# Four engines' step orders rearranged in a two-layer network on one core

## The chip, the cores and the metric

The kernel runs on one NeuronCore of a Trainium2 chip. The metric is the device time of one execution in microseconds (us). The core has four compute engines that run side by side, each through its own list of instructions in order: TensorE (PE in the rows; its weight loads are PEld), VectorE (DVE), ScalarE (ACT) and GpSimd (POOL). SyncE (SP) issues most of the transfers. The engines meet only at semaphores.

## The reference

Two post-norm layers, over 8 batches of 256 tokens with 128 features, all in float32:

```python
x = _layernorm(x + _L0_attn_ref(x, Wq, Wkv, Wo, bo))      # 16 heads of 64, 4 KV heads, rope, full softmax over 256 keys
x = _layernorm(x + _L0_ffn_ref(x, weight, bias))          # x and weight quantised to FP6 (E2M3) in blocks of 32, one 128x128 matmul
x = _layernorm(x + _L1_attn_ref(x, ...))                  # local attention in segments of 64 (8 heads) + attention over the segments' means (4 heads)
x = _layernorm(x + _L1_ffn_ref(x, Wr, br, W1, b1, W2, b2))  # one of 8 experts a token: relu(x W1 + b1) W2 + b2, times its probability
```

Weights and biases come as inputs, and every output row of 8 x 256 x 128 is written.

## The kernel before

The work of one batch is cut into some sixty small steps; a step is one engine's part of one operation. A step is written as a word: its kind, an index, and as many primes as the batch that it works on lies behind the newest one. So `S.2'` are the attention scores of the third pair of heads for the batch before the newest, and `t_QK.0''` belongs to the batch two behind.

Each engine has two lists of such words: PE_ORDER, ACT_ORDER, DVE_ORDER and POOL_ORDER for one turn of the loop, and PE_TAIL, ACT_TAIL, DVE_TAIL and POOL_TAIL for what is left at the end. A function `sweep` runs the loop's list for eight turns (a step whose batch doesn't exist yet is left out), and then the tail's. Turns 3 to 7 of TensorE and ScalarE are a hardware loop; VectorE and GpSimd have all turns written out:

```python
for kind, c, back in steps(order):
    b = (newest, one_back, two_back)[back]
    if b is not None:
        step(b, kind, c)
```

So the order of the words is the order of an engine's instructions, and nothing else sets it. A step waits on semaphores for the steps of other engines that it reads, and for the buffers that it writes to come free.

A batch goes through these steps. In the first attention most steps have eight indices, one for each pair of heads (`max` and `exp` two for each, `K` one for each half of the keys):

- `X` transposes the input (TensorE, L813), `xT` and `xTlo` split it in a high and a low part (ScalarE, VectorE), `K`, `V`, `Q` project it by three matmuls each (TensorE, L796 to L798). `qrt` multiplies by the rope's tables (VectorE, L1454), `qrope` adds the two halves (GpSimd, L705); `krt`, `krope` (L699) and `kd` do the same for the keys, and `Vsb` copies V.
- `S` computes scores (TensorE, L867), `max` their negative maximum (VectorE, L1462), `exp` the exponentials and their sums (ScalarE, L1193), `rsums` the reciprocal sums (VectorE, L1469), `norm` divides by them (GpSimd, L710, on the buffer probs), `Peven` and `Podd` transpose the two halves (TensorE, L881), `PTeven` and `PTodd` copy those (ScalarE, L1201), `O` multiplies by V (TensorE, L895), `oT` copies (ScalarE, L1207).
- `f_Wo` is the output projection (TensorE, L910, 32 matmuls). Then come the first layer norm and the quantised matmul: `f_res` (GpSimd, L685, adds residual and bias), `f_stats` (VectorE, L1393 to L1409; the reciprocal root on GpSimd, L678), `f_norm` (VectorE L1427, GpSimd L685), `f_quant` (VectorE, L1312 to L1330), `f_z` and `f_xd` (GpSimd, L755 and L760), `f_xdT` (TensorE, L791 on xd), `f_F` (TensorE, L920), and `f_stats.1`, `f_norm.1` again for the second norm.
- The steps named `t_` are the second layer for the batch two behind: `t_x2T` (TensorE, L791 on xa), `t_QK` (L931, L932), `t_V`, `t_means`, `t_kL`, `t_SL`, `t_Gp`, `t_SG`, `t_softG`, `t_PL`, `t_OL`, `t_Y3`, `t_x3T`, `t_LG`, `t_pos`, and `t_route`, `t_slot`, `t_scatter` (GpSimd, L732 and L738), which send each token's row to its expert's part of a table in memory.
- The steps named `w.` set weights up (TensorE, ScalarE, VectorE, GpSimd), once, in turn 1; VectorE's are at L1358 among others.
- The steps named `z_` stand in the tail alone: the sorted table's eleven pairs of blocks of 128 rows go through their experts (`z_e` loads the expert's index, `z_T`, `z_up`, `z_hT`, `z_down` on TensorE), through the last layer norm (`z_stats`, `z_norm` on VectorE, `z_rstd` on GpSimd, L744), and out by an indirect transfer that GpSimd issues (`z_out`, L748, two transfers a pair). The last batch isn't sorted; `t_up`, `t_down`, `t_moe` compute all its experts.

Of the kernel before, what the change touches and what calls it, by code (L numbers as in the profile page):

```python
# [83 lines left out]
def constants():  # L84
# [38 lines left out]
    t_QK.0'' Peven.3' O.1' t_V.0'' S.5' Podd.3' t_SL.1'' t_SL.0'' O.2' Peven.4' t_Gp.0'' S.6' t_SG.0'' Podd.4'
    t_PL.0'' O.3' t_OL.0'' Peven.5' t_oLT.0'' S.7' Podd.5' t_Y3.0'' O.4' Peven.6' O.5' t_x3T.0'' Podd.6' t_LG.0''
    Peven.7' O.6' Podd.7' t_pos.0'' O.7' f_Wo.0' f_Wo.1' z_e.0' z_e.1' z_e.2' z_e.3' z_T.0' z_T.1' z_up.0' z_T.2'
    z_hT.0' z_e.4' z_up.1' z_T.3' f_xdT.0' z_e.5' z_up.2' f_F.0' z_T.4' z_hT.1' z_e.6' z_up.3' z_down.0' t_x2T.0'
    z_e.7' z_up.4' t_QK.0' z_T.5' z_down.1' t_V.0' t_SL.1' t_SL.0' z_hT.2' t_Gp.0' z_e.8' z_up.5' t_SG.0' z_hT.3'
    z_T.6' t_PL.0' z_down.2' t_OL.0' z_T.7' z_hT.4' t_oLT.0' z_e.9' z_up.6' z_T.8' t_Y3.0' z_e.10' z_up.7' z_T.9'
    z_down.3' z_hT.5' z_down.4' t_x3T.0' z_hT.6' z_up.8' z_down.5' z_T.10' z_hT.7' t_LG.0' z_down.6' z_hT.8' z_up.9'
    t_1hot.0' z_up.10' t_up.0' z_down.7' t_up.1' t_down.0' t_up.2' z_hT.9' t_down.1' z_down.8' z_hT.10' t_up.3'  # L130
    t_down.2' z_down.9' t_up.4' t_down.3' t_up.5' z_down.10' t_down.4' t_up.6' t_down.5' t_up.7' t_down.6' t_down.7'
    t_moe.0'
"""
ACT_ORDER = """
    PTodd.0' exp.4' exp.5' w.0' oT.0' w.1' PTeven.1' PTodd.1' f_xdTsb.0'' exp.6' exp.7' PTeven.2' w.2'
    w.3' w.10' PTodd.2' exp.8' exp.9' xT.0 w.4' w.5' PTeven.3' oT.1' t_x2Tsb.0'' PTodd.3' exp.10' t_qL.0'' exp.11'
# [6 lines left out]
    t_qL.0'' exp.8' exp.9' PTeven.3' oT.1' PTodd.3' exp.10' exp.11' oT.2' t_expL.1'' t_expL.0'' PTeven.4' PTodd.4'
    t_expG.0'' t_pLT.0'' t_pLT1.0'' exp.12' exp.13' oT.3' t_oLTsb.0'' PTeven.5' t_oGT.0'' PTodd.5' exp.14' exp.15'
    oT.4' PTeven.6' oT.5' t_x3Tsb.0'' PTodd.6' PTeven.7' t_lexp.0'' oT.6' PTodd.7' oT.7' z_hi.0' z_hi.1' z_relu.0'
    z_hi.2' z_hTs.0' z_hi.3' f_xdTsb.0' z_relu.1' z_relu.2' z_relu.3' z_hi.4' z_hTs.1' t_x2Tsb.0' t_qL.0' z_hi.5'
    z_hTs.2' t_expL.1' z_relu.4' t_expL.0' t_expG.0' t_pLT.0' t_pLT1.0' z_hTs.3' z_hi.6' z_hi.7' t_oLTsb.0' t_oGT.0'
# [1545 lines left out]
```

## Time and profile before

| | us |
|---|---|
| median of 3 runs | 510.79 (509.84 to 510.97) |
| the profiled execution | 510.6 |
| its span | 508.8 |
| TensorE busy in the span | 449.1 (88%) |
| VectorE busy | 351.3 (69%) |
| ScalarE busy | 299.7 (59%) |
| GpSimd busy | 273.2 (54%) |

The span runs from the first to the last instruction of the core, and the 1.8 us to the profiled execution's own time lie around it. Busy shares are means over stretches with different limits. The first 40 us or so load weights and fill the pipeline; then follow the turns, and from about 380 us on the tail.

### The profile page before, as it was taken

Reading aid. Unit: us, or ns where it says so; the run is one execution under the profiler, and the core shown is the slowest. Engines: PE = TensorE matmul, PEld = TensorE weight load, DVE = VectorE, ACT = ScalarE, POOL = GpSimd, SP = SyncE. Lnnn points to the kernel's source line nnn. Section 1 sums busy time; section 2 is a strip of 40 time slices with the busy share of each in tenths; the row PEclk is TensorE's granted clock in tenths of the full one; section 3 lists DMA queues with packets and bytes.
Section 4 is the critical chain, followed back from the end, with each engine's and each line's share of the span. In section 5 each row is a group of like instructions: output and inputs, shape, how many; then the busy total and the mean of one; then the engine's idle time right before and its main releaser. Section 6 shows DMA issues by size and latency. Waiting matters only on the chain.

```text
span 508.8 us, 11452 instructions
## 1 busy us (share of the span) xinstructions
PE 449.1 (88%) x3563; PEld 343.5 (68%) x3563; DVE 351.3 (69%) x971; ACT 299.7 (59%) x913; POOL 273.2 (54%) x282
## 2 busy tenths in 40 slices
...
DMA packets 31284, 19.28 MB, mean 38 GB/s; under 512 B 3093, under 2 KB 29758, under 8 KB 31244
## 3 DMA queue, kind: packets, MB, share of 16 engines
...
q8 instruction: 17, 0.28, 0.2%
q14 instruction: 23, 0.19, 0.1%
...
## 4 chain that ended last, share of the span: by engine, by line
PE 54%; DVE 19%; issue 12%; ACT 6%; POOL 5%; DMA 2%; SPq 1%; POOLq 0%; ACTq 0%; DVEq 0%
PE pS L867 10%; PE pP L881 9%; PE pO L895 7%; ACT probs L1193 5%; PE f_bank L910 4%; PE pQ L796 4%; DVE negmax L1462 3%; PE pQ L798 3%; PE pQ L797 3%; POOL out L748 2%; DVE qrt L1454 2%; PE pT L950 2%; POOL probs L710 1%; PE pT L981 1%; DMA wq<-in_L_attn_Wq 1%
## 5 line engine op out<-in xcount | busy, mean ns | idle before, releaser
L710 POOL TENSOR_TENSOR probs<-probs,rsums 128x1024 f32<-128x1024 f32 x64 | 121.6, 1900 | 105.4 <-DVE rsums L1469 105.3
L1193 ACT ACTIVATE probs<-pS,negmax 128x256 f32<-128x256 f32 x256 | 117.9, 477 | 41.9 <-DVE negmax L1462 40.9
L1201 ACT ACTIVATE probsT<-pP 128x512 f32<-128x512 f32 x128 | 77.1, 602 | 57.4 <-PE pP L881 56.9
L1462 DVE TENSOR_REDUCE negmax<-pS 128x2 f32<-128x512 f32 x128 | 82.0, 682 | 15.3 <-PE pS L867 14.8
L881 PE MATMUL pP<-cst,probs 128*128 128x128 f32 x512 | 83.1, 285 | 6.9 <-POOL probs L710 3.8
L881 PEld LDWEIGHTS pP<-cst,probs 128*128 128x128 f32 x512 | 55.0, 142 | 37.0 <-issue 23.0
L867 PE MATMUL pS<-kd,qrope 64*128 64x256 f32 x512 | 73.8, 407 | 6.6 <-ACT probs L1193 5.4
L895 PE MATMUL pO<-probsT,V 128*64 128x256 f32 x512 | 69.0, 390 | 1.2 <-ACT oT L1207 0.7
L867 PEld LDWEIGHTS pS<-kd,qrope 64*128 64x128 f32 x512 | 45.0, 188 | 22.8 <-ACT probs L1193 9.1
L1454 DVE TENSOR_TENSOR qrt<-pQ,cst 128x512 f32<-128x512 f32 x64 | 43.7, 682 | 16.4 <-PE pQ L798 16.0
L705 POOL TENSOR_TENSOR qrope<-qrt 128x256 f32<-128x256 f32 x64 | 46.3, 728 | 14.4 <-DVE qrt L1454 14.4
L1193 ACT ACTIVATION_READ_ACCUMULATOR probs<-pS,negmax 128x1 f32 x256 | 53.9, 210 | 0.0
L796 PE MATMUL pQ<-xT_hi,wq_hi 128*128 128x256 f32 x128 | 42.1, 329 | 7.6 <-DVE qrt L1454 6.8
L895 PEld LDWEIGHTS pO<-probsT,V 128*64 128x64 f32 x512 | 31.9, 136 | 24.6 <-issue 12.8
L798 PE MATMUL pQ<-xT_hi,wq_lo 128*128 128x256 f32 x128 | 36.7, 287 | 0.0
L797 PE MATMUL pQ<-xT_lo,wq_hi 128*128 128x256 f32 x128 | 36.7, 287 | 0.0
L1207 ACT ACTIVATE oT<-pO 128x256 f32<-128x256 f32 x64 | 25.2, 394 | 17.8 <-PE pO L895 17.8
L678 POOL TENSOR_TENSOR rstd<-moments,epow 128x2 f32<-128x2 f32 x25 | 17.7, 707 | 30.6 <-DVE moments L1400 30.6
L796 PEld LDWEIGHTS pQ<-xT_hi,wq_hi 128*128 128x128 f32 x128 | 24.9, 195 | 11.8 <-DVE qrt L1454 9.7
L910 PE MATMUL f_bank<-wo,oT 128*128 128x128 f32 x256 | 30.0, 275 | 0.5 <-ACT oT L1207 0.5
L910 PEld LDWEIGHTS f_bank<-wo,oT 128*128 128x128 f32 x256 | 29.2, 192 | 0.9 <-ACT oT L1207 0.9
L797 PEld LDWEIGHTS pQ<-xT_lo,wq_hi 128*128 128x128 f32 x128 | 25.1, 196 | 0.0
...
## 6 DMA issues: line engine op xcount, KB each, us to landing
...
```

Source lines behind the costliest of these rows:

```text
L710: g.tensor_tensor(probs[:, c % 2], probs[:, c % 2], rsums[:, c % 2, :].unsqueeze(2).to_broadcast([P, 2 * TT, N]), ALU.mult).then_inc(probs ...
L796: mm(o, a_hi, b_hi, start=True, stop=False)
L797: mm(o, a_hi, b_lo, start=False, stop=False)
L798: return mm(o, a_lo, b_hi, start=False, stop=True)
L867: last = mm(pS[:, h, t * N:(t + 1) * N], qrope[rows, c % 2, t * P:(t + 1) * P], kd[rows, kv, :], start=True, stop=True)
L881: last = tr(pP[:, kt * N + t * P:kt * N + (t + 1) * P], probs[:, c % 2, h * TT + t, kt * P:(kt + 1) * P], ident)
L895: last = mm(pO[h * DH:(h + 1) * DH, 0:N], V[:, kt, kv * DH:(kv + 1) * DH], probsT[:, c % 2, h, kt * N:(kt + 1) * N], start=(kt == 0), stop ...
L910: last = mm(pF[:, c * D:(c + 1) * D], oT[:, p, c * P:(c + 1) * P], wo[:, p, :], start=(p == 0), stop=(p == PAIRS - 1))
L1193: s.activation(probs[:, pair % 2, k, :], pS[:, h, t * N:(t + 1) * N], ACT.Exp, bias=negmax[:, pair % 2, k:k + 1], accum_out=psums[:, pair ...
L1201: s.activation(probsT[:, c % 2, h, :], pP[:], ACT.Copy).then_inc((pTeven_ready, pTodd_ready)[h], 1)
L1454: v.tensor_tensor(qrt[:, c % 2, :], pQ[:].rearrange("p a c -> p (a c)"), cossin, ALU.mult).then_inc(qrt_ready, 1)
L1462: v.tensor_reduce(negmax[:, pair % 2, h * TT:(h + 1) * TT], pS[:, h, :].rearrange("p (t k) -> p t k", k=N), AX.X, ALU.max, negate=True).th ...
```

## The change

The words of all eight lists are put in another order; nothing else is touched. A turn's boundary moves as well: what used to be the last steps of a turn's list (on TensorE `V`, `Peven.0` and `Q.4`, which go with a prime now) is the first of the next. For that reason the tails take those steps in, and apart from them each list has the words that it had. The loop's lists of TensorE and GpSimd, and GpSimd's tail up to its second third, before and after:

```diff
 PE_ORDER = """
-    S.2' Podd.0' w.0' w.1' Q.5' Peven.1' O.0' S.3' Podd.1' f_xdT.0'' Q.6' f_F.0'' Peven.2' w.2' Q.7' w.3' S.4'
-    Podd.2' w.4' t_x2T.0'' w.5' O.1' Peven.3' X.0 S.5' Podd.3' w.6' w.7' t_QK.0'' Peven.4' O.2' t_V.0'' S.6' Podd.4'
...
-    t_oLT.0'' Podd.6' t_Y3.0'' Peven.7' Q.0 O.6' Podd.7' Q.1 t_x3T.0'' S.0 O.7' t_LG.0'' w.9' V.0 Q.2 f_Wo.0'
-    f_Wo.1' S.1 t_pos.0'' Q.3 Peven.0 Q.4
+    V.0' Peven.0' Q.4' S.2' Podd.0' Q.5' O.0' Peven.1' w.0' w.1' S.3' Podd.1' f_xdT.0'' w.2' Q.6' f_F.0'' w.3'
+    w.4' O.1' Peven.2' S.4' Podd.2' Q.7' w.5' O.2' w.6' t_x2T.0'' Peven.3' S.5' w.7' t_QK.0'' X.0 w.8' Podd.3'
...
+    t_LG.0'' Q.2 f_Wo.0' f_Wo.1' S.1 Q.3 t_pos.0''
 """
 DVE_ORDER = """
...
-    w.2' w.3' w.4' t_stats.2'' qrt.0 t_norm.2'' qrt.1 w.5' max.0 max.1 t_route.0'' w.6' w.7' qrt.2 rsums.0
-    t_route.1'' w.8' w.9' f_stats.0' max.2 max.3 qrt.3 f_norm.0' f_quant.0' rsums.1 qrt.4 max.4 max.5 f_quant.1'
-    f_quant.2' rsums.2 qrt.5 max.6 max.7 qrt.6 f_stats.1' rsums.3 t_slot.0'' f_norm.1'
...
+    t_vL.0'' max.12' max.13' t_sL.1'' t_sL.0'' w.1' rsums.6' t_G.0'' w.2' xTlo.0 t_sG.0'' max.14' max.15' krt.0
+    w.3' t_softG.0'' t_oL.0'' rsums.7' krt.1 w.4' t_stats.2'' qrt.0 t_norm.2'' w.5' w.6' qrt.1 max.0 max.1
+    t_route.0'' t_route.1'' qrt.2 w.7' w.8' rsums.0 w.9' f_stats.0' max.2 max.3 qrt.3 f_norm.0' f_quant.0' qrt.4
+    rsums.1 max.4 max.5 f_quant.1' f_quant.2' qrt.5 rsums.2 max.6 max.7 f_stats.1' t_slot.0''
 """
 DVE_TAIL = """
...
-    t_sL.0' t_G.0' t_sG.0' t_softG.0' z_norm.0' z_stats.1' z_lo.6' t_oL.0' z_lo.7' z_norm.1' z_stats.2' z_lo.8'
...
+    z_lo.0' f_quant.1' z_lo.1' f_quant.2' z_lo.2' f_stats.1' z_lo.3' f_norm.1' z_stats.0' z_lo.4' z_norm.0'
+    t_means.0' t_kL.0' z_lo.5' t_vL.0' t_sL.1' t_sL.0' t_G.0' t_sG.0' z_stats.1' z_lo.6' t_softG.0' z_norm.1'
...
 """
```

On TensorE, within a turn of the loop, from the transposition of the second layer's input (L791) on: L895 is `O`, L881 `Podd` and `Peven`, L813 (with L808 and L811, which wait and set a register) is `X`, L867 is `S` (here `S.5`), L931 and L932 are `t_QK`. Before:

```order
L791 MATMUL pT<-cst,xa 128x128 x2
L895 MATMUL pO<-probsT,V 64x256 x4
L881 MATMUL pP<-cst,probs 128x128 x4
L808 ISA
L811 REGISTER_ALU
L813 MATMUL pQ<-cst,x_in 128x128 x2
L862 REGISTER_ALU
L867 MATMUL pS<-kd,qrope 128x256 x4
```

The same place after the change:

```order
L895 MATMUL pO<-probsT,V 64x256 x4
L923 ISA
L791 MATMUL pT<-cst,xa 128x128 x2
L881 MATMUL pP<-cst,probs 128x128 x4
L862 REGISTER_ALU
L867 MATMUL pS<-kd,qrope 128x256 x4
L930 ISA
L931 MATMUL pT<-aT,wT 128x256
L932 MATMUL pT<-aT,wT 128x256
L808 ISA
L811 REGISTER_ALU
L813 MATMUL pQ<-cst,x_in 128x128 x2
```

`O.1` used to stand between L791 and `Peven.3`; now it stands earlier, and `O.2` ahead of L791. `X` moved from ahead of `S.5` to behind `t_QK`.

On GpSimd, in the middle of a turn, from `f_norm.0` (L685 on bf_bc) on: L755 is `f_z`, L710 the `norm` steps 1 and 2, L705 the `qrope` steps, L760 `f_xd`. Before:

```order
L685 TENSOR_TENSOR xb<-xa,bf_bc 128x256
L755 TENSOR_TENSOR z<-xa,rscale 128x256
L710 TENSOR_TENSOR probs<-probs,rsums 128x1024
L705 TENSOR_TENSOR qrope<-qrt 128x256 x2
L760 TENSOR_TENSOR xd<-zr,scale 128x256
L710 TENSOR_TENSOR probs<-probs,rsums 128x1024
L705 TENSOR_TENSOR qrope<-qrt 128x256
```

After:

```order
L685 TENSOR_TENSOR xb<-xa,bf_bc 128x256
L755 TENSOR_TENSOR z<-xa,rscale 128x256
L710 TENSOR_TENSOR probs<-probs,rsums 128x1024
L760 TENSOR_TENSOR xd<-zr,scale 128x256
L710 TENSOR_TENSOR probs<-probs,rsums 128x1024
L705 TENSOR_TENSOR qrope<-qrt 128x256
L678 TENSOR_TENSOR rstd<-moments,epow 128x2
L705 TENSOR_TENSOR qrope<-qrt 128x256
```

`f_xd` follows `norm.1` directly now; `qrope.3` moved ahead of `f_norm.0`, and `qrope.4` behind `norm.2`.

In GpSimd's tail, from `f_norm.1` of the last batch (L685 on bout_bc) on: L744 is `z_rstd`, L748 `z_out`, L678 the reciprocal root of the last batch's third norm. Before:

```order
L685 TENSOR_TENSOR xb<-xa,bout_bc 128x256
L744 TENSOR_TENSOR zrstd<-zmoments,epow 128x2 x2
L748 DMA out<-probs 2048x128 x4
L744 TENSOR_TENSOR zrstd<-zmoments,epow 128x2
L678 TENSOR_TENSOR rstd<-moments,epow 128x2
```

After:

```order
L685 TENSOR_TENSOR xb<-xa,bout_bc 128x256
L744 TENSOR_TENSOR zrstd<-zmoments,epow 128x2
L748 DMA out<-probs 2048x128 x2
L744 TENSOR_TENSOR zrstd<-zmoments,epow 128x2
L748 DMA out<-probs 2048x128 x2
L744 TENSOR_TENSOR zrstd<-zmoments,epow 128x2 x2
L678 TENSOR_TENSOR rstd<-moments,epow 128x2
```

Each `z_out` follows a `z_rstd` now, where two `z_rstd` and then two `z_out` stood together.

## Rows read from the trace of the kernel before

**Rows 1.** Windows: us, busy us (x count) PE PEld DVE ACT POOL, clock, DMA, GB/s.

```profile
71.67:125.11 53.44, 49.49 (x396) 37.33 (x395) 39.37 (x102) 33.60 (x106) 31.96 (x29) 0.97 0.02 6
125.11:176.00 50.89, 48.50 (x400) 36.63 (x399) 37.59 (x102) 33.72 (x106) 29.65 (x29) 1.00 0.03 9
...
328.78:379.68 50.90, 48.49 (x401) 36.64 (x400) 37.61 (x102) 33.71 (x106) 29.55 (x29) 1.00 0.03 6
379.68:427.93 48.25, 44.48 (x358) 32.02 (x357) 38.00 (x110) 28.94 (x92) 26.55 (x27) 1.00 0.02 7
427.93:464.17 36.24, 25.47 (x203) 20.36 (x204) 23.68 (x72) 12.21 (x28) 7.38 (x10) 0.91 0.19 44
464.17:508.80 44.63, 34.55 (x265) 32.33 (x265) 23.03 (x98) 13.70 (x29) 27.84 (x32) 0.93 0.08 24
277.97:295.16 17.19, 15.71 (x117) 11.59 (x118) 16.46 (x46) 10.37 (x36) 10.99 (x11) 1.00 0.00 0
```

**Rows 2.** Timeline of TensorE, one turn: start, us, instruction, [idle before <-releaser].

```profile
285.09 0.66 PE L881 MATMUL pP<-cst,probs 128*128 128x128 f32 x4 [0.62 <-POOL probs L710]
285.67 1.08 PE L895 MATMUL pO<-probsT,V 128*64 128x256 f32 x8
...
288.81 0.44 PE L791 MATMUL f_bank<-cst,xd 128*128 128x128 f32 x2 [0.28 <-POOL xd L760]
...
290.66 0.66 PE L881 MATMUL pP<-cst,probs 128*128 128x128 f32 x4 [0.15 <-POOL probs L710]
...
291.97 1.13 PE L867 MATMUL pS<-kd,qrope 64*128 64x256 f32 x8
...
295.34 0.38 PE L813 MATMUL pQ<-cst,x_in 128*128 128x128 f32 x2
296.26 1.13 PE L867 MATMUL pS<-kd,qrope 64*128 64x256 f32 x8 [0.53 <-ACT probs L1193]
...
323.61 0.36 PE L796 MATMUL pO<-wkv_hi,xT_hi 128*128 128x256 f32 x1
...
324.41 0.28 PE L796 MATMUL pQ<-xT_hi,wq_hi 128*128 128x256 f32 x1
...
325.12 3.73 PE L910 MATMUL f_bank<-wo,oT 128*128 128x128 f32 x32
```

**Rows 3.** Timeline of VectorE, same turn.

```profile
288.10 0.18 DVE L1469 RECIPROCAL rsums<-psums 128x4 f32<-128x4 f32 x1
288.19 0.68 DVE L1454 TENSOR_TENSOR qrt<-pQ,cst 128x512 f32<-128x512 f32 x1
...
296.24 0.18 DVE L1469 RECIPROCAL rsums<-psums 128x4 f32<-128x4 f32 x1 [1.07 <-ACT probs L1193]
```

**Rows 4.** Timeline of GpSimd (POOL), same turn.

```profile
284.99 1.41 POOL L705 TENSOR_TENSOR qrope<-qrt 128x256 f32<-128x256 f32 x2
288.14 0.62 POOL L760 TENSOR_TENSOR xd<-zr,scale 128x256 f32<-128x256 f32 x1 [1.74 <-DVE zr L1330]
288.71 1.89 POOL L710 TENSOR_TENSOR probs<-probs,rsums 128x1024 f32<-128x1024 f32 x1
```

**Rows 5.** Timeline of TensorE, first turn of the table above.

```profile
77.46 0.39 PE L796 MATMUL pQ<-xT_hi,wq_hi 128*128 128x256 f32 x1 [3.31 <-DVE qrt L1454]
```

**Rows 6.** Line L1358 on VectorE: all instances (min/median/max ns), then three in the timeline.

```profile
L1358 DVE TENSOR_TENSOR w_lo<-w,w_hi x4: 659/1028/1769, 49.5 to 61.6; 128x512 fp32r<-128x512 f32 x4
...
58.57 3.67 DVE L1358 TENSOR_TENSOR w_lo<-w,w_hi 128x512 fp32r<-128x512 f32 x3
```

**Rows 7.** Timeline of GpSimd, tail.

```profile
461.12 0.69 POOL L744 TENSOR_TENSOR zrstd<-zmoments,epow 128x2 f32<-128x2 f32 x1 [12.22 <-DVE zmoments L1661]
461.99 1.06 POOL L748 DMA_INDIRECT out<-probs  x1 [0.17 <-issue]
...
504.80 0.74 POOL L678 TENSOR_TENSOR rstd<-moments,epow 128x2 f32<-128x2 f32 x1
```

**Rows 8.** Timeline of VectorE, tail.

```profile
501.62 0.26 DVE L1400 BATCH_NORM_AGGREGATE moments<-stats 128x2 f32<-128x9 f32 x2
```

More of the change, by code:

```diff
@@ L123 @@
[L123 to L132, printed above, removed]
+    Peven.0' V.0' Q.4' S.2' Podd.0' O.0' Peven.1' S.3' Q.5' Podd.1' f_xdT.0'' Q.6' f_F.0'' O.1' Peven.2' S.4'
```

72 lines of the change are left out of this document (40 added, 32 removed).

## The prediction, made before the changed kernel was timed

> **What bounds the kernel now.** I began with the table of busy time by stretch [rows 1]. Stretches are cut where f_Wo ends, because that step closes a turn. Five turns, 125.11 to 379.68, repeat to within 0.07 us at 50.9 us each; in the first and the last of them TensorE is busy 48.50 of 50.89 us and 48.49 of 50.90 us, so it idles 2.4 us a turn, while VectorE works 37.6, ScalarE 33.7 and GpSimd 29.6 us. TensorE sets the pace, and its order can win at most those 2.4 us. The other stretches have more air: the first turn shown, 71.67 to 125.11, is 2.53 us longer than the mean of the five (254.57 / 5 = 50.91); in 427.93 to 464.17 TensorE is busy 25.47 of 36.24 us, in 464.17 to 508.80 34.55 of 44.63 us.
>
> Next I looked where in a turn TensorE waits [rows 2]: .62 at 285.09 for norm.1, .28 at 288.81 for xd, .15 at 290.66 for norm.2, .53 at 296.26 for exp.9; those four make 1.58 of the 2.4 us, and they lie in the 18 us behind f_Wo, whose sums VectorE takes up at 277.97. The reason stands in the row for 277.97 to 295.16: VectorE works 16.46 of 17.19 us there [rows 1], and its first true wait, 1.07 us for exp.9, comes at 296.24 [rows 3]. In this stretch VectorE (maxima, the norm's statistics, the quantiser) sets the time; from S.5 at 296.26 to the next f_Wo at 325.12 TensorE does.
>
> **The change, part by part.**
>
> *TensorE in the loop.* A turn gets shorter if work moves from the part that TensorE sets into the part that VectorE sets. V now stands behind f_Wo: 324.41 − 323.61 = .80 us leave the dense part. O.2 goes ahead of t_x2T and S.5: 1.08 us, the duration of its like O.0 at 285.67 [rows 2]. X goes the other way, from ahead of S.5 to behind it: .38 at 295.34. Net .80 + 1.08 − .38 = 1.50 us. Against it, S.4 slips: from f_xdT to S.4 are 291.97 − 288.81 = 3.16 us now; Q.7 leaves that piece (.71, by 325.12 − 324.41 for a Q), the wait of .15 is gone, O.1 enters it (1.08): 3.16 − .71 − .15 + 1.08 = 3.38, .22 later. I add .08 for the maxima behind it, an estimate: half of the .15 of the wait that it replaces. So 1.50 − .30 = 1.2 us a turn, and five turns give **−6.0**. The bounds are 0 (every filled gap comes back as a later S.5, since VectorE keeps its own pace) and the whole idle time, 5 × 2.4 = 12. I take the middle because V and O.2 fit into waits that the rows show (.62 + .28 + .15 + .53 = 1.58).
>
> *GpSimd in the loop.* qrope.4 goes behind f_xd and norm.2. Now a pair of qropes is done at 284.99 + 1.41 = 286.40, and S.4, which reads it, starts at 291.97: 5.57 us to spare [rows 2, 4]. Changed: on VectorE rsums.2, which norm.2 reads, stands behind qrt.5 (today 288.10 and then 288.19 with .68 us [rows 3]), so it is done near 288.10 + .68 + .18 = 288.96; norm.2 then takes 1.89 (288.71 today, right behind f_xd's .62), and one qrope 1.41 / 2 = .70: done near 291.6, against S.4 at 288.81 + 3.38 = 292.2. That leaves .6 instead of 5.6: I cost it at nothing, and its cover is the time that TensorE needs for Q.6, F, O.1 and Peven.2. If norm.2 comes d later than this, S.4 comes d − .6 later. f_res and f_norm.1 go into idle time of GpSimd (20 us of each turn [rows 1]): nothing, with 0 as one bound and .7 a turn as the other (an estimate by one qrope), should one of them stand ahead of a late norm.
>
> *VectorE in the loop.* qrt.4, qrt.5 and the quantiser's neighbours swap places; the steps are the same, so the 16.46 us stay. Ends: 0, and .68 (one qrt) a turn either way, inside the bounds above.
>
> *First turn.* There TensorE waits 3.31 us for qrt.3 at 77.46 [rows 5]: VectorE is behind, since the weight set-up stood together just before (L1358, three in one piece at 58.57, 3.67 us [rows 6]). The change spreads these steps over the idle places. The turn gets the steady 1.2 and, as I guess with no row to say more, half of its excess: 1.2 + 2.53 / 2 = **−2.45**; bounds 0 and 1.2 + 2.53 = 3.7.
>
> A rule bears on that. Beside GpSimd's norms a VectorE operation with two inputs in SBUF is slow here: the four of L1358 take from 659 to 1769 ns for one shape [rows 6]. The Trainium skill, page "SBUF — State Buffer", section "Who interferes with whom", says that such an operation and a GpSimd one that reads SBUF share a port, which the earlier one holds for the whole instruction. No row tells which w step will meet which norm. If each of w.2 to w.4 does, they cost 3 × (1.77 − .66) = 3.3 us more than their shortest.
>
> *Tail up to 427.93* (48.25 us, TensorE 44.48 [rows 1]). V of the last batch moves in here: +.80. Half of it finds idle time (3.8 us are there): **+.4**; bounds +.8 and −1.5 (the reordered waits pay as in a turn).
>
> *Tail behind 427.93.* GpSimd has done z_rstd.0 by 461.12 − 12.22 = 448.90, idles those 12.22 us until z_rstd.1, and only then sends z_out.0, from 461.99 [rows 7], since the order has VectorE run z_norm.0 behind the last batch's local and global softmax. The change runs z_norm.0 ahead of t_means and z_out.0 directly behind z_rstd.0. Its two DMA issues (1.06 each, behind a gap of .17) and z_rstd.1 (.69) leave GpSimd's full end: 2 × 1.23 + .69 = 3.1. What is late there: the last rstd starts at 504.80 although its moments were there at 501.62 + .26 = 501.88 [rows 8], 2.92 late, behind the queue of z_out. That is less than 3.1, so I take **−2.9**, all of the lateness. TensorE's 36.24 − 25.47 = 10.8 us of idle time in 427.93 to 464.17 shrink by a tenth, as z_hT, z_up and t_ steps alternate more: **−1.1**, an estimate by that row. Sum **−4.0**, bounds 0 (the chain through x2T, QK, Y3, LG of the last batch is what ends, and keeps its length) and −7 (2.9 and four tenths of 10.8).
>
> Sum: −6.0 − 2.45 + .4 − 4.0 = −12.05. The profiled execution took 510.6 us (span 508.8 and 1.8 around it), .2 below the median of the runs, 510.79. 510.6 − 12.05 = **498.6 us**.
>
> **Rivals.**
> 1. *Half the gain.* Where VectorE has no gap, a TensorE wait that is filled comes back later: S.5 waits for exp.9, which waits for VectorE's maxima. For it: 16.46 of 17.19. Against it: the V that leaves the dense part is then still .80 shorter. With .5 a turn: 2.5 + 1.1 (first turn) − .4 + 2.9 = 6.1, **504.5**.
> 2. *The lock.* w.2 to w.4 each meet a norm. Today the three in one piece took 3.67 − 3 × .66 = 1.69 over their shortest, then 3.3: 1.6 more in VectorE's queue; the first turn wins .8 in place of 2.45, **500.2**. For it: one already takes 1.77. Against it: one of the four took .66. (This is what the rule of the Trainium skill's "SBUF — State Buffer", "Who interferes with whom", would do here.)
> 3. *Slower: qrope.4.* With .6 to spare, S.4 hangs on norm.2, in six turns. At d = 2.6 it costs 6 × (2.6 − .6) = 12 and eats the whole gain; from there on the kernel is slower. At d = 3.4: 6 × 2.8 = 16.8, 510.6 − 12.05 + 16.8 = **515.4**. For it: GpSimd works through f_xd and norm.2 without a gap. Against it: norm.2 follows f_xd without a gap now (288.14 + .62 against 288.71), and its rsums is .7 late, not 2.6.
> 4. *No effect.* The waits of TensorE are only what the records leave over, and it goes at its own pace: **510.6**. Against it: the waits have a named releaser in every turn.
>
> **How the numbers follow.** Forecast 498.6, on its own 494.5 to 502: .50 (and .02 for more than that). Rival 2 .13, rival 1 .22, rival 3 .10, rival 4 .03. The range 492 to 507 leaves out rivals 3 and 4 and part of the ends. A run tells .2%, 1 us, from no change: faster .50 + .02 + .13 + .22 = .87, the same .03, slower .10.
>
> **What will show it.** A turn of about 49.7 us; V behind f_Wo without a wait ahead of it; the waits of Peven.1 and S.5 gone or under .2; VectorE without a gap behind f_Wo; S.4 not waiting for qrope (if it does, rival 3); no 3.31 in the first turn; L1358 with two or three instances near 1.77 (rival 2) or none; z_out.0 near 447 to 450, and the last rstd right behind its moments. I am wrong if S.5 comes later by as much as V and O.2 take, or if a step on ScalarE, which I moved past at no cost (33.7 of 50.9 us), comes late for TensorE.

## The result and the profile after

The changed kernel takes 492.03 us (median of 4 runs, 491.3 to 492.58), the kernel before 510.88 beside it (4 runs): a ratio of 0.962, interval 0.9598 to 0.9642. The forecast of a faster kernel held, its size did not: 19 us were won, 12 were forecast, and carried over to the 510.79 shown ahead the ratio gives 491.4, just under the range. A second set of runs of the changed kernel gave 492.43, ratio 0.9613 (0.9592 to 0.9635).

Where it came from, by the starts of f_Wo in the two profiled executions (spans 508.8 and 490.8 us):

| stretch | before | after | difference | forecast |
|---|---|---|---|---|
| start to the first f_Wo shown | 68.01 | 67.11 | -.90 | 0 |
| first full turn | 53.44 | 49.91 | -3.53 | -2.45 |
| five turns | 254.56 | 249.68 | -4.88 | -6.0 |
| tail up to f_Wo | 48.08 | 49.18 | +1.10 | +.4 |
| tail behind it | 84.71 | 74.92 | -9.79 | -4.0 |
| sum | | | -18.00 | -12.05 |

The first line is chance: in all profiles together that f_Wo starts between 65.4 and 68.4 us, with the same lists too. The line that missed by most is the last.

The windows of the changed kernel answer to [rows 1] (same columns). The row from 120.69 is a steady turn: TensorE is busy 48.78 of 49.91 us, where it was 48.50 of 50.89. In the row from 419.55, TensorE idles 35.45 − 30.12 = 5.3 us, where the row from 427.93 had 10.8. The first row is the last batch's chain from f_Wo to t_moe; before it is 424.09 to 498.97.

```profile
415.88:484.71 68.83, 62.64 (x499) 56.17 (x499) 44.88 (x163) 25.56 (x56) 33.71 (x40) 0.98 0.14 38
70.78:120.69 49.91, 48.44 (x397) 36.22 (x396) 36.52 (x97) 34.38 (x106) 30.89 (x28) 1.00 0.02 7
120.69:170.60 49.91, 48.78 (x400) 36.66 (x399) 37.36 (x102) 34.31 (x106) 29.68 (x29) 1.00 0.03 9
370.37:419.55 49.18, 45.42 (x364) 32.31 (x363) 36.13 (x110) 29.60 (x93) 28.02 (x28) 1.00 0.03 8
419.55:455.00 35.45, 30.12 (x252) 25.81 (x251) 26.95 (x89) 14.11 (x32) 11.01 (x14) 0.95 0.20 48
455.00:490.80 35.80, 29.28 (x220) 26.91 (x219) 19.55 (x81) 11.45 (x25) 24.48 (x27) 0.98 0.09 27
```

The same window of the kernel before:

```profile
424.09:498.97 74.88, 63.41 (x498) 56.14 (x498) 47.12 (x168) 25.91 (x56) 32.55 (x38) 0.95 0.14 36
```

So TensorE's work there is the same, within .8 us; its idle time is 74.88 − 63.41 = 11.47 before and 68.83 − 62.64 = 6.19 after. Those 5.3 us are a little over half of the 9.79 won behind f_Wo's start. TensorE's busy time gives .8, and the other 3.7 lie behind t_moe: from its start to the end of the span are 508.8 − 498.97 = 9.8 us before and 490.8 − 484.71 = 6.1 after.

One turn of the loop on TensorE answers to [rows 2]: V stands behind f_Wo without a wait (272.73), O.2 at 287.28 ahead of S.5, X behind it. The named waits of norm.1, norm.2 and exp.9 are gone. One is left, .77 us for xd at 281.54, longer than the .28 before.

```profile
266.83 3.73 PE L910 MATMUL f_bank<-wo,oT 128*128 128x128 f32 x32
...
272.73 0.36 PE L796 MATMUL pO<-wkv_hi,xT_hi 128*128 128x256 f32 x1
...
281.54 0.44 PE L791 MATMUL f_bank<-cst,xd 128*128 128x128 f32 x2 [0.77 <-POOL xd L760]
...
284.78 1.13 PE L867 MATMUL pS<-kd,qrope 64*128 64x256 f32 x8
...
287.28 1.08 PE L895 MATMUL pO<-probsT,V 128*64 128x256 f32 x8
...
289.10 1.13 PE L867 MATMUL pS<-kd,qrope 64*128 64x256 f32 x8
...
291.13 0.38 PE L813 MATMUL pQ<-cst,x_in 128*128 128x128 f32 x2
...
316.76 1.50 PE L910 MATMUL f_bank<-wo,oT 128*128 128x128 f32 x12
```

GpSimd, to be read beside [rows 4]: norm.2 waits .20 for its rsums, and the moved qrope is done at 283.53 + .73 = 284.26. S.4 starts at 284.78: .52 us to spare.

```profile
281.68 1.89 POOL L710 TENSOR_TENSOR probs<-probs,rsums 128x1024 f32<-128x1024 f32 x1 [0.20 <-DVE rsums L1469]
283.53 0.73 POOL L705 TENSOR_TENSOR qrope<-qrt 128x256 f32<-128x256 f32 x1
```

Two views of the tail, beside [rows 7, 8]. TensorE: f_Wo, the first z_T behind 3.35 us without a named releaser, f_xdT, t_LG, t_moe.

```profile
415.88 3.84 PE L910 MATMUL f_bank<-wo,oT 128*128 128x128 f32 x32 [0.48 <-ACT oT L1207]
423.08 0.41 PE L1034 MATMUL pQ<-cst,probs 128*128 128x128 f32 x2 [3.35 <-issue]
...
429.06 0.44 PE L791 MATMUL f_bank<-cst,xd 128*128 128x128 f32 x2
...
458.35 0.51 PE L1010 MATMUL pT<-wr,aT 128*128 128x8 f32 x4
...
484.71 0.44 PE L1119 MATMUL pT<-cst,moeT 128*128 128x128 f32 x2 [0.47 <-ACT moeT L1280]
```

GpSimd: t_scatter starts 2.1 us ahead of f_Wo (before: .1), z_out.0 at 437.14 (before: 461.99), and the last rstd waits for its moments, instead of these for it.

```profile
413.75 1.09 POOL L738 DMA_INDIRECT rows_by_expert<-xrow,slot  x1 [2.55 <-DVE slot L1610]
...
437.14 1.06 POOL L748 DMA_INDIRECT out<-probs  x1 [1.54 <-DVE probs L1666]
...
486.78 0.72 POOL L678 TENSOR_TENSOR rstd<-moments,epow 128x2 f32<-128x2 f32 x1 [0.49 <-DVE moments L1400]
```

Two more lines of the kernel before, VectorE's z_norm.9 and GpSimd's z_rstd.10, belong to the 3.7 us behind t_moe:

```profile
497.04 0.61 DVE L1666 SCALAR_TENSOR_TENSOR kd<-krt,zmoments,zrstd 128x128 f32<-128x128 f32 x2 [3.78 <-POOL zrstd L744]
499.07 0.69 POOL L744 TENSOR_TENSOR zrstd<-zmoments,epow 128x2 f32<-128x2 f32 x1 [2.13 <-DVE zmoments L1661]
```

There z_norm.9 waits for z_rstd.9, which GpSimd's list has behind four stores in a row (z_out.7 and z_out.8). So z_rstd.10 starts after t_moe (498.97), with four more stores between it and the last rstd. In the changed list z_out.8 stands behind z_rstd.9, and z_rstd.10 starts at 480.53, 4.2 us ahead of t_moe. That this place makes the 3.7 us is read from the rows; no run puts it back alone.

### The profile page after: what moved, and what is told of

Same layout as the page of the kernel before. It is cut to its first block, busy times and chain, and to the rows that moved or that the text cites. A ratio compares the mean times of both kernels' runs of the same rounds, so it can differ in the third digit from the quotient of the medians.

```text
span 490.8 us, 11474 instructions
## 1 busy us (share of the span) xinstructions
PE 449.8 (92%) x3563; PEld 343.8 (70%) x3563; DVE 345.3 (70%) x971; ACT 303.6 (62%) x913; POOL 274.3 (56%) x282
## 4 chain that ended last, share of the span: by engine, by line
PE 67%; issue 11%; DVE 9%; POOL 7%; ACT 3%; DMA 1%; SPq 0%; POOLq 0%; DVEq 0%; ACTq 0%
PE pS L867 12%; PE pP L881 10%; PE pO L895 10%; PE f_bank L910 5%; PE pQ L796 4%; PE pT L950 3%; PE pQ L798 3%; PE pQ L797 3%; POOL out L748 3%; ACT probs L1193 2%; PE pT L938 2%; POOL probs L710 1%; PE pT L981 1%; PE pT L972 1%; PE pT L791 1%
## 5 line engine op out<-in xcount | busy, mean ns | idle before, releaser
L710 POOL TENSOR_TENSOR probs<-probs,rsums 128x1024 f32<-128x1024 f32 x64 | 121.5, 1898 | 100.2 <-DVE rsums L1469 100.1
L881 PE MATMUL pP<-cst,probs 128*128 128x128 f32 x512 | 81.9, 282 | 2.4 <-ACT probsT L1201 1.3
L867 PE MATMUL pS<-kd,qrope 64*128 64x256 f32 x512 | 74.5, 410 | 2.1 <-ACT probs L1193 1.2
L881 PEld LDWEIGHTS pP<-cst,probs 128*128 128x128 f32 x512 | 55.1, 141 | 26.9 <-issue 23.5
L895 PE MATMUL pO<-probsT,V 128*64 128x256 f32 x512 | 69.1, 389 | 4.8 <-ACT probsT L1201 2.8
L705 POOL TENSOR_TENSOR qrope<-qrt 128x256 f32<-128x256 f32 x64 | 47.0, 735 | 22.7 <-DVE qrt L1454 22.7
L867 PEld LDWEIGHTS pS<-kd,qrope 64*128 64x128 f32 x512 | 45.1, 190 | 16.4 <-ACT probs L1193 5.6
L895 PEld LDWEIGHTS pO<-probsT,V 128*64 128x64 f32 x512 | 33.6, 136 | 27.2 <-issue 17.3
L796 PE MATMUL pQ<-xT_hi,wq_hi 128*128 128x256 f32 x128 | 43.2, 337 | 1.8 <-DVE qrt L1454 1.0
L678 POOL TENSOR_TENSOR rstd<-moments,epow 128x2 f32<-128x2 f32 x25 | 17.6, 706 | 23.7 <-DVE moments L1400 23.5
```

Of the source, the lines that this page charges most:

```text
L705: g.tensor_tensor(qrope[:, c % 2, :], qrt[:, c % 2, 0:N], qrt[:, c % 2, N:2 * N], ALU.add).then_inc(qrope_ready, 1)
L710: g.tensor_tensor(probs[:, c % 2], probs[:, c % 2], rsums[:, c % 2, :].unsqueeze(2).to_broadcast([P, 2 * TT, N]), ALU.mult).then_inc(probs ...
L796: mm(o, a_hi, b_hi, start=True, stop=False)
L867: last = mm(pS[:, h, t * N:(t + 1) * N], qrope[rows, c % 2, t * P:(t + 1) * P], kd[rows, kv, :], start=True, stop=True)
L881: last = tr(pP[:, kt * N + t * P:kt * N + (t + 1) * P], probs[:, c % 2, h * TT + t, kt * P:(kt + 1) * P], ident)
L895: last = mm(pO[h * DH:(h + 1) * DH, 0:N], V[:, kt, kv * DH:(kv + 1) * DH], probsT[:, c % 2, h, kt * N:(kt + 1) * N], start=(kt == 0), stop ...
```

## The experiments

Twelve edits, one repetition of the changed kernel, and one kernel with added work were run, each beside the kernel before on the same chip. "All as changed" means that the rest is the changed kernel's. Undone edits are to be compared with its ratio of 0.961 to 0.962; .001 is .5 us.

**Do the loop and the tail add up?** `e1_loop_only` has the changed loop lists and the old tail lists, `e2_tail_only` the reverse (the three to five steps of each engine that the moved boundary shifts are put where the list needs them):

```diff
 PE_TAIL = """
-    Peven.0' V.0' Q.4' S.2' Podd.0' O.0' Peven.1' S.3' Q.5'
...
+    V.0' Peven.0' Q.4' S.2' Podd.0' Q.5' O.0' Peven.1' S.3'
...
```

> The loop's lists as changed, the tail's lists in the old order (the steps that the moved turn boundary shifts are put at the tail's head or left out of it). In the two traces the first 67 us, the first full turn and the five steady turns are shorter by .9, 3.5 and 4.9 us, 9.3 in all. If the stretches add up, this kernel takes 510.9 - 9.3 = 501.6 us, or up to .8 more for V, which the tail now takes in: 501.6 to 502.4. The rival, that the loop's new order also leaves the tail better or worse off (its last batch starts in another state): under 500.5 or over 503.5.

> The loop's lists as before, the tail's lists as changed. The tail after the last turn is 8.7 us shorter in the changed trace (1.1 longer up to f_Wo, 9.8 shorter behind it); V is not in the tail here, so up to .8 less. If the stretches add up: 510.9 - 8.7 = 502.2, down to 501.4. By the terms of the prediction (-4.0 behind f_Wo, and no +.4) it would be 506.9; the rival, that the tail's gain needs the loop's new order, gives 505 to 511.

Measured: 502.74 us, ratio 0.9811 (0.978 to 0.9842), and 502.14 us, ratio 0.9816 (0.9784 to 0.9849); -9.7 and -9.4 us by the ratios, 19.1 together, each known to about 1.6 us. Within that the parts add up. The tail's gain needs nothing of the loop's new order, and V in the old tail cost 48.51 − 48.08 = .43 us.

**Ahead of f_Wo or behind it?** `e3_old_behind_wo`: from f_Wo of the last batch on every engine has its old order.

```diff
 PE_TAIL = """
-    z_T.0' z_e.4' z_T.1' z_up.0' z_e.5' z_T.2' z_up.1' f_xdT.0'
...
+    z_T.0' z_T.1' z_up.0' z_T.2' z_hT.0' z_e.4' z_up.1' z_T.3' f_xdT.0'
...
```

> All lists as changed, except that every engine's order behind f_Wo of the last batch is the old one. Three theories on the 9.8 us won behind f_Wo. (P) The part ahead of f_Wo sends the sorted rows off earlier (t_scatter starts 2.1 us ahead of f_Wo instead of .1), and the first block of the sorted table is transposed 1.6 us earlier after f_Wo; the rest comes from the order behind it: 492.0 + 9.8 - 1.6 to 2.0 = 499.8 to 500.2. (Q) All comes from the order behind f_Wo: 501.8. (R) All comes from the earlier rows: 492 to 494.

Measured: 500.66 us, ratio 0.9781 (0.9754 to 0.9809), 8.2 us slower than the changed kernel. That is nearest to P, though the intervals don't quite shut out Q; the first z_T starts 7.18 us behind f_Wo here, as in the changed kernel (7.20; 8.81 before), which is P's first step. From f_Wo to t_moe TensorE idles 9.0 us (11.47 before, 6.19 after), so by idle time 2.5 us went with the part ahead of f_Wo and 2.8 with the order behind it; 1.9 of the 2.5 are lost again here, as TensorE is busy 65.26 us instead of 63.41. From t_moe to the end are 498.6 − 488.68 = 9.9 us, as in the kernel before: the 3.7 us behind t_moe belong to the order behind f_Wo.

**Four places in the tail, undone one at a time.** `e4_late_out`, VectorE and GpSimd:

```diff
 DVE_TAIL = """
-    z_lo.4' z_norm.0' t_means.0' t_kL.0' z_lo.5' t_vL.0' t_sL.1' t_sL.0' t_G.0' t_sG.0' z_stats.1'
+    z_lo.4' t_means.0' t_kL.0' z_lo.5' t_vL.0' t_sL.1' t_sL.0' t_G.0' t_sG.0' z_norm.0' z_stats.1'
 POOL_TAIL = """
-    z_rstd.0' z_out.0' z_rstd.1' z_out.1'
+    z_rstd.0' z_rstd.1' z_out.0' z_out.1'
```

> All as changed, except that z_norm.0 stands directly ahead of z_stats.1 again on VectorE and z_out.0 behind z_rstd.1 on GpSimd, so that the first four indirect stores go out together. By the prediction's own step GpSimd's full end carries two issues more, 2 x 1.23 = 2.5 us: 494.5. The rival: GpSimd's end is not full in the changed kernel (idle 1.5, 2.1, 1.3 and 1.5 us between its stores behind 448), so that the two issues fit in there, and the last batch's chain on TensorE ends at the same time: 492.0 to 492.8.

Measured: 493.34 us, ratio 0.9651 (0.9616 to 0.9686), some 1.6 us slower (the two kernels' intervals overlap), between the two expectations, and by another way than either. At the end nothing changed: the last rstd starts .09 us behind the end of its moments, as in the changed kernel, and from t_moe to the end are 6.1 us in both. It is in the middle that four stores in a row (GpSimd's timeline, the first and the last of them) hold up z_rstd.2. VectorE's z_norm.2 waits 2.33 us for it (.65 in the changed kernel), and TensorE's z_T.9 then 1.22 us for VectorE:

```profile
446.21 0.69 POOL L744 TENSOR_TENSOR zrstd<-zmoments,epow 128x2 f32<-128x2 f32 x1 [11.30 <-DVE zmoments L1661]
447.07 1.06 POOL L748 DMA_INDIRECT out<-probs  x1 [0.17 <-issue]
...
451.00 0.97 POOL L748 DMA_INDIRECT out<-probs  x1 [0.30 <-issue]
```

```profile
452.83 0.61 DVE L1666 SCALAR_TENSOR_TENSOR probs<-krt,zmoments,zrstd 128x128 f32<-128x128 f32 x2 [2.33 <-POOL zrstd L744]
...
456.38 0.41 PE L1034 MATMUL pQ<-cst,kd 128*128 128x128 f32 x2 [1.22 <-DVE wq_hi L1641]
```

`e6_blocks_ahead`, TensorE:

```diff
 PE_TAIL = """
-    t_x3T.0' z_down.5' t_LG.0' z_T.10' z_up.9' z_hT.7' t_1hot.0'
+    t_x3T.0' z_down.5' z_T.10' z_up.9' z_hT.7' t_LG.0' t_1hot.0'
```

> All as changed, except that in the tail three steps of the sorted blocks (z_T.10, z_up.9, z_hT.7, about 2 us of TensorE) stand ahead of the last batch's t_LG, as such steps did before, instead of behind it. Theory of the chain: the last batch's steps are one long chain, every block step ahead of one of them delays it, and the same work is later missing where the chain waits: t_LG 2.0 us later after f_Wo, t_moe and the end 1 to 2 us later, 493 to 494. The rival, that TensorE is full there and only its sum counts: end within .4 of the changed kernel's, 492.0 to 492.4.

Measured: 494.87 us, ratio 0.9679 (0.9647 to 0.9711), 3 us slower: the theory of the chain, and more than it asked. t_1hot, which waits for the route from t_LG, has nothing ahead of it any more that fills the wait, 1.74 us on TensorE:

```profile
462.46 0.38 PE L1086 MATMUL pT<-cst,onehot 128*16 128x128 f32 x2 [1.74 <-DVE onehot L1585]
```

Less than 2 us behind the end of that wait the granted clock falls to 1.2 GHz for a while (windows; the clock, a mean, is the third column from the end). From t_up on to t_moe it takes 24.2 us instead of 22.8. In all t_moe comes 3.8 us later behind f_Wo: .7 by f_F, ahead of the moved steps, 1.6 from f_F to t_1hot, 1.5 from there on:

```profile
459.00:463.00 4.00, 2.27 (x20) 2.07 (x20) 1.71 (x10) 0.31 (x2) 2.30 (x3) 1.00 0.12 40
463.00:468.00 5.00, 5.00 (x33) 5.00 (x32) 3.46 (x15) 2.55 (x6) 2.82 (x4) 0.66 0.06 16
468.00:473.00 5.00, 4.81 (x39) 4.48 (x38) 2.95 (x12) 1.68 (x3) 4.28 (x5) 1.00 0.11 35
```

`e9_pos_late`, TensorE:

```diff
 PE_TAIL = """
-    O.5' Peven.7' t_pos.0'' Podd.7' O.6' O.7' f_Wo.0'
+    O.5' Peven.7' Podd.7' O.6' t_pos.0'' O.7' f_Wo.0'
```

> All as changed, except that in the tail t_pos stands behind Podd.7 and O.6 again, so that VectorE's t_slot and GpSimd's t_scatter of the last sorted batch come some 1.7 us later, about when f_Wo starts. Theory of the early rows: the first z_T comes as much later after f_Wo (8.8 instead of 7.2 us), f_quant behind z_lo and the whole last batch with it: 1 to 1.7 us, 493.0 to 493.7. The rival: the last batch's chain doesn't hang on the rows, as TensorE only waits elsewhere: 491.7 to 492.4.

Measured: 495.21 us, ratio 0.9672 (0.9654 to 0.969), 2.7 us slower: the early rows matter. The first z_T starts 8.44 us behind f_Wo, 1.24 later, and has a named releaser, the rows' transfer; t_moe comes 2.0 us later, 1.4 of it idle time of TensorE and .6 busy time:

```profile
415.77 3.84 PE L910 MATMUL f_bank<-wo,oT 128*128 128x128 f32 x32 [0.48 <-ACT oT L1207]
424.21 0.50 PE L1034 MATMUL pQ<-cst,probs 128*128 128x128 f32 x2 [4.60 <-DMA probs<-rows_by_expert]
```

`e10_blocks_first`, TensorE:

```diff
 PE_TAIL = """
-    z_T.0' z_e.4' z_T.1' z_up.0' z_e.5' z_T.2' z_up.1' f_xdT.0' z_T.3' z_hT.0' f_F.0' z_up.2'
+    z_T.0' z_T.1' z_up.0' z_T.2' z_hT.0' z_e.4' z_up.1' z_T.3' f_xdT.0' z_e.5' z_up.2' f_F.0'
```

> All as changed, except that TensorE's list between the first z_T and f_F of the last batch is the old one: z_hT.0 and z_T.3 ahead of f_xdT, z_up.2 ahead of f_F. Theory of the chain: f_F comes later by those three steps, .4 + .2 + 1.1 = 1.7 us, and with it everything behind: 493.0 to 494.0 (more if a longer wait lets the granted clock fall for longer). The rival, that only TensorE's sum of work counts: 492.0 to 492.4.

Measured: 496.95 us, ratio 0.9711 (0.9685 to 0.9737), 4.6 us slower; single runs lie between 495.15 and 499.81. f_F comes 18.93 us behind f_Wo instead of 14.11, and t_moe 5.0 us later. Of these 5.0, 1.7 us are idle time, and 3.3 us TensorE being busy longer with the same work: the mean granted clock is .50 to .71 in the 16 us behind 420.38 (.50 is 1.2 GHz; a steady turn has 1.00, 2.4 GHz):

```profile
420.38:425.38 5.00, 0.75 (x3) 0.40 (x4) 3.19 (x12) 0.38 (x1) 2.06 (x3) 0.71 0.24 56
425.38:430.38 5.00, 3.98 (x16) 2.99 (x16) 3.84 (x10) 1.26 (x3) 0.62 (x1) 0.50 0.30 63
430.38:436.38 6.00, 5.50 (x26) 5.51 (x27) 0.01 (x1) 2.23 (x5) 0.00 (x0) 0.52 0.26 62
```

That split belongs to the one profile: a run of the same kernel with a mean clock of .995 over its span, as in the changed kernel's profile (.981 in this one), still took 496.61 us.

Idle time of TensorE from f_Wo to t_moe, in all kernels of this part (length less busy time, one row of windows each):

| kernel | length | busy | idle | idle over the changed kernel |
|---|---|---|---|---|
| changed | 68.83 | 62.64 | 6.19 | |
| e9_pos_late | 70.86 | 63.25 | 7.61 | 1.42 |
| e10_blocks_first | 73.83 | 65.90 | 7.93 | 1.74 |
| e4_late_out | 70.91 | 63.81 | 7.10 | .91 |
| e6_blocks_ahead | 72.61 | 65.06 | 7.55 | 1.36 |
| sum of the four | | | | 5.43 |
| before | 74.88 | 63.41 | 11.47 | 5.28 |

Each of the four places costs idle time, and none of them was a term of its own but z_out.0. That their sum comes so near to 5.28 shows less than it seems to. The three places behind f_Wo sum to 4.0, where e3, which undoes all of the order there, has 2.8. In two more profiles with the old tail, of e1 and of e12 below, TensorE idles 10.7 and 10.6 us, not 11.47. And by length the four add 13 us to a stretch that the change shortened by 6. Idle and busy time trade against each other, by what the clock does in each profile.

**The loop.** `e5_v_ahead` puts V back, `e8_o2_behind` O.2 and O.3:

```diff
 PE_ORDER = """
-    V.0' Peven.0' Q.4' S.2'
+    Peven.0' Q.4' S.2'
...
-    t_LG.0'' Q.2 f_Wo.0'
+    t_LG.0'' V.0 Q.2 f_Wo.0'
```

```diff
 PE_ORDER = """
-    Q.7' w.5' O.2' w.6' t_x2T.0'' Peven.3'
+    Q.7' w.5' w.6' t_x2T.0'' Peven.3'
...
-    t_V.0'' O.3' Peven.4' S.6' Podd.4' t_SL.1''
+    t_V.0'' Peven.4' O.2' S.6' Podd.4' O.3' t_SL.1''
```

> All as changed, except that V stands ahead of Q.2 and f_Wo again, on TensorE alone. The prediction's step: V's .80 us go back to the part of the turn that TensorE sets, while the part behind f_Wo keeps its length, since VectorE sets it there up to f_xd, and TensorE's wait for xd grows from .77 to about 1.6. Turns of 49.93 become 50.7, six of them make 4.8, less .4 for the V that leaves the tail: 496.4 us. The rival, that TensorE sets the whole turn: the turn stays at 49.9, 492 us; between the two, .5 a turn, 494.5 to 495.

> All as changed, except that O.2 stands behind Peven.4 and O.3 behind Podd.4 in the loop again (with their oT copies on ScalarE). By the prediction's step O.2's 1.08 us go back to the part that TensorE sets, and S.5 comes no earlier, as it waits for exp.9: 1.0 a turn, six turns, 498. If S.5 comes earlier by what O.2 leaves, the turn stays: 492 to 492.5.

Measured: 497.34 us, ratio 0.9733 (0.9702 to 0.9763), turns of 50.64, .71 longer; and 497.84 us, ratio 0.9741 (0.971 to 0.9772), turns of 50.67, .74 longer. Both are the prediction's step, at .9 and .7 of its price. In e5 f_xdT comes 285.22 − 270.67 = 14.55 us behind f_Wo, with V between the two in the changed kernel 281.54 − 266.83 = 14.71: the part that VectorE sets does not shrink when V leaves it. That the wait for xd would grow had been expected, and it does not; the room shows ahead of it, in part as a wait for qrt.

```profile
270.67 3.73 PE L910 MATMUL f_bank<-wo,oT 128*128 128x128 f32 x32
...
277.52 0.39 PE L796 MATMUL pQ<-xT_hi,wq_hi 128*128 128x256 f32 x1 [0.29 <-DVE qrt L1454]
...
285.22 0.44 PE L791 MATMUL f_bank<-cst,xd 128*128 128x128 f32 x2 [0.77 <-POOL xd L760]
```

In e8 the room that O.2 leaves opens as waits for xa and exp.9:

```profile
284.71 0.44 PE L791 MATMUL f_bank<-cst,xd 128*128 128x128 f32 x2 [0.77 <-POOL xd L760]
...
291.04 0.44 PE L791 MATMUL pT<-cst,xa 128*128 128x128 f32 x2 [0.66 <-DVE xa L1427]
...
292.17 1.13 PE L867 MATMUL pS<-kd,qrope 64*128 64x256 f32 x8 [0.26 <-ACT probs L1193]
```

**The first turn.** `e7_setup_old` puts VectorE's set-up steps back; `e12_setup_spread` is the kernel before with those steps alone at their new places:

```diff
 DVE_ORDER = """
-    krt.0 w.3' t_softG.0'' t_oL.0'' rsums.7' krt.1 w.4' t_stats.2''
+    krt.0 t_softG.0'' t_oL.0'' rsums.7' krt.1 w.2' w.3' w.4' t_stats.2''
```

> All as changed, except that VectorE's weight set-up steps w.0 to w.9 stand at their old places (w.2 to w.4 together). The first full turn was 2.5 us longer than the others before and is as long as they are (49.91) now. If the set-up's place did that, this kernel's first turn is 51.5 to 52.4 and its time 493.6 to 494.5. The rival, that the other lists (TensorE's V and O.2, which give VectorE room there too) did it: first turn 49.9 to 50.3, 492 us.

> The kernel before, with VectorE's set-up steps w.0 to w.9 alone at the changed places. Before, TensorE waited 3.31 us in the first full turn, and the granted clock was at the lower level for 3.4 us right behind that wait. By the run that put the set-up back, its place is worth 1.9 us. If that is all, the first turn falls from 53.4 to 51.5. Theory of the clock: the shorter wait doesn't let the clock fall, and the turn gains its 1.7 us too: 50.9 or less, and the kernel 510.9 - 2.5 = 508.4 or less. If the turn stays above 52.5, the other lists did it.

Measured: 494.27 us, ratio 0.9688 (0.9645 to 0.973), first turn 51.87, 1.96 longer; and 508.07 us, ratio 0.9925 (0.991 to 0.994), first turn 50.85 instead of 53.44, 2.59 shorter. The set-up's place is the cause. What differs between the two is the clock: before, the granted clock was .97 over that turn, in both of these it is 1.00. Three waits of TensorE in e7 make 1.91 us, none as long as the 3.31 of [rows 5]:

```profile
72.65 0.39 PE L796 MATMUL pQ<-xT_hi,wq_hi 128*128 128x256 f32 x1 [1.19 <-DVE qrt L1454]
...
74.71 0.66 PE L881 MATMUL pP<-cst,probs 128*128 128x128 f32 x4 [0.37 <-POOL probs L710]
75.72 0.39 PE L796 MATMUL pQ<-xT_hi,wq_hi 128*128 128x256 f32 x1 [0.35 <-DVE qrt L1454]
```

**The wait ahead of the first z_T.** `e13_lazy_experts` takes the loads of expert numbers from ahead of the first z_T, `e11_warm` adds matmuls there that nobody reads:

```diff
 PE_TAIL = """
-    f_Wo.1' z_e.0' z_e.1' z_e.2' z_e.3' z_T.0' z_e.4' z_T.1' z_up.0' z_e.5' z_T.2' z_up.1' f_xdT.0'
+    f_Wo.1' z_T.0' z_e.0' z_T.1' z_up.0' z_e.1' z_T.2' z_up.1' z_e.2' f_xdT.0'
...
```

```diff
+                if kind == "z_warm":
+                    pe.wait_ge(exp_ready, B * HEADS * TT)
+                    for k in range(24):
+                        mm(pS[:, 1, 0:P], ident, wo[:, k % PAIRS, :], start=True, stop=True)
```

> All as changed, except that in the tail each load of a block pair's expert numbers (z_e, two register loads on TensorE's queue, about .4 us each) stands directly ahead of the block pair's z_up instead of four of them ahead of the first z_T. In the changed kernel TensorE idles 3.35 us ahead of z_T.0 with no engine named, and eight such loads make 3.4 us. Theory of the filled wait: z_T.0 starts 5 to 5.5 us after f_Wo instead of 7.2, as its rows are there by then, TensorE does 1 to 2 us of the blocks' work earlier, and since it is full behind f_F until t_moe, the end comes 1 to 2 us earlier: 490.0 to 491.0. The rival, that the last batch's chain through VectorE's f_quant sets what follows and the rest of the wait only moves: 491.6 to 492.4.

> All as changed, with 24 matmuls of 128 columns more that nobody reads (2.8 us), in TensorE's wait of 3.4 us for the sorted table's first rows, behind the last batch's f_Wo. In the changed kernel the granted clock is at the lower level for 3.4 us right behind that wait. Theory of the clock: the wait is what lets it fall; filled, the clock stays at the upper level and the steps there, which lose 1.6 us of TensorE's time, gain .7 to 1.5: 490.5 to 491.4. The rival, that the clock falls for another reason or that these steps wait for other engines: 492.0 to 492.4.

Measured: 494.64 us, ratio 0.965 (0.9625 to 0.9675), 1.9 us slower than the changed kernel; and 497.12 us, ratio 0.9724 (0.9704 to 0.9744). In e13 the first z_T starts 5.70 us behind f_Wo, near what was expected, but the second waits 2.08 us (1.08 in the changed kernel) for VectorE's z_lo, which stands behind the first norm in VectorE's list; so f_F comes no earlier (14.30 against 14.11). From f_F to t_LG, where some of the loads stand now, it takes 29.95 us instead of 28.36, and TensorE idles 1.93 us of them instead of .68. Whether the loads make those waits is not shown: the longest, .78 us, names ScalarE.

```profile
416.96 3.84 PE L910 MATMUL f_bank<-wo,oT 128*128 128x128 f32 x32 [0.48 <-ACT oT L1207]
422.66 0.44 PE L1034 MATMUL pQ<-cst,probs 128*128 128x128 f32 x2 [1.86 <-DMA probs<-rows_by_expert]
425.18 0.66 PE L1034 MATMUL pQ<-cst,probs 128*128 128x128 f32 x2 [2.08 <-DVE wq_hi L1641]
...
434.07 0.32 PE L1075 MATMUL pO<-wq,first_rows 128*128 x1 [0.78 <-ACT probsT L1277]
```

In e11 the added matmuls start only behind a wait of 3.22 us, as their place in the list is behind the loads, and last 5.62 us, not the 2.8 expected (the trace has 48 of them, two for each), so that all of the tail comes 5 us later. The wait was not filled. The clock did stay at 1.00 in this profile, behind a wait about as long as the changed kernel's. So that wait alone need not let it fall. Nor would the clock have won anything there: f_F follows the first z_T after 6.9 us with the fall and after 6.9 without it.

```profile
414.18 3.84 PE L910 MATMUL f_bank<-wo,oT 128*128 128x128 f32 x32 [0.48 <-ACT oT L1211]
421.24 5.62 PE L1030 MATMUL pS<-wo,cst 128*128 128x128 f32 x48 [3.22 <-issue]
426.70 0.38 PE L1038 MATMUL pQ<-cst,probs 128*128 128x128 f32 x2
```

**Once more.** `e14_changed_again` is the changed kernel, unedited.

> The changed kernel once more, beside the run above on the same chip. In eight profiles so far the granted clock was at the lower level behind the last f_Wo for 3.4, 6.8, 10.2 or 13.7 us; with the changed order from z_T.0 to f_F for 3.4 to 6.8, with the old one for 6.8 to 13.7. If the order decides it, this profile shows 3.4 to 6.8 us again and f_F 14.1 to 14.9 us behind f_Wo; if it is chance alone, it may be longer, and f_F later than 15.

Measured: 492.43 us; f_F 14.10 us behind f_Wo, t_moe 68.79 (before 18.68 and 74.88). From z_T.0 to f_F the nine profiles with the new order of TensorE have f_F 14.1 to 16.1 us behind f_Wo (16.1 where the rows come late), the five with the old one 17.9 to 19.9. That is the order. Within each group the clock adds up to 2.5 us of busy time. The old order behind f_Wo also lets the clock stay down longer, by the runs that had no profile too: with the changed loop and that order (e1, e3) the mean clock over the span is .975 to .988 in eight runs, in the nine of the changed kernel .989 to .995.

None of these kernels is faster than the changed one.

## Why the prediction was right or wrong

**The step that failed: "TensorE's 10.8 us of idle time ... shrink by a tenth ... -1.1".** They shrink by half: 10.77 to 5.33 us between the windows from f_Wo's end, 11.47 to 6.19 up to t_moe. I had taken the last batch's chain as given in length, and the blocks' steps as filling between it. The runs show the reverse: the chain from f_Wo through f_F, t_LG and t_1hot to t_moe sets when t_moe comes, and in both runs that put block steps ahead of one of its links (e6, e10) the links behind came later. Three places I had not priced: t_pos, which starts the rows for the first z_T (1.4 us of idle time), z_hT.0, z_T.3 and z_up.2 ahead of f_F (1.7), and the three block steps ahead of t_LG (1.4). These are prices of single edits, and don't add up to the 5.3 (see e3); how the 5.3 us divide stays open.

**z_out.0, -2.9: the size came, the cause was another.** The last rstd was 2.92 us behind its moments ([rows 7, 8]), now it is .09, and the end behind t_moe is 3.7 us shorter. But it stays as short when z_out.0 is sent late again (e4). "GpSimd's full end" was the wrong reading: at 499.07 GpSimd had waited 2.13 us for VectorE, so its queue was not full there. The rows point to z_out.8 ahead of z_rstd.9 instead, which was no term of the sum; that -2.9 was nearly met is luck. What z_out.0 gives is .9 us of TensorE's idle time in the middle, by way of VectorE's z_norm.2.

**First turn, -2.45 against -3.53.** Right cause, wrong size: "half of its excess" was all of it. 1.96 us are the set-up's place (e7); in the kernel before the clock also fell behind the wait of 3.31 us, and alone the set-up is worth 2.59 (e12). The rest is the steady turn's .97.

**Five turns, -6.0 against -4.88.** The mechanism held, its sizes were priced too high: S.5 starts 22.27 us behind f_Wo's start, 22.06 before, .21 later (.30 forecast); from S.5 to f_Wo 27.66 instead of 28.86, -1.20 (-1.50 forecast). V alone is worth .71 (e5), O.2 with O.3 .74 (e8), where .80 and 1.08 were priced: some of what they leave opens as small waits. That first turn and five turns together came out right (-8.41 against -8.45) is luck: the one was forecast 1.1 too small, the other 1.1 too large.

**qrope.4 at nothing, with .6 us to spare:** .52. The slower case, which hung on norm.2 being 2.6 us late, did not come: norm.2 waits .20.

**Tail up to f_Wo, +.4 against +1.10.** V costs .43 in the old order (e1). In the new one the stretch takes 49.14 and 49.03 us without V (e2, e5), against 49.18 with it: nearly all of the +1.10 is the new order itself. It isn't t_pos's place: with t_pos late it is 49.19 (e9).

**The lock.** L1358's four instances take 660, 680, 1340 and 1410 ns in the changed kernel, 4.09 us together against .66 + 3.67 = 4.33 [rows 6], so this rival had no part. The two slow ones start while a norm runs on GpSimd, and the norm that starts during a fast one takes 2.25 us instead of 1.89. That agrees with what the Trainium skill says in "SBUF — State Buffer", "Who interferes with whom".
